# Transformer layer on eight cores: V of the last twelve heads by seven products in a stage of its own, kept in DRAM

## The chip, the cores and the metric

The kernel runs on the 8 cores of one Trainium2 chip, as one program without communication between cores. Each core works on its own half of the query rows of one of four sequences: two cores share a sequence, and each computes K and V for all 2048 tokens of it. The metric is the device time of the slowest core, in microseconds. A core has TensorE (matmuls, results go to the eight banks of PSUM), VectorE, ScalarE, GpSimd and SyncE (which only issues transfers here), each with its own instruction stream; they wait for each other on semaphores.

## What is computed

One layer: attention with a norm ahead of it, then a feed-forward part with a norm ahead of it. The scores above the diagonal are set to zero before the softmax, not to minus infinity, so every query also takes part of V's later rows (the kernel adds these by sums over blocks, the "suffix" tiles).

```
x = x + attn(layernorm(x));  x = x + ffn(layernorm(x))        # x: 4 x 2048 x 2048, f32
attn: q = x@Wq, k = x@Wk, v = x@Wv, 16 heads of 128
      scores = (q . k) * tril(ones);  softmax(scores / 2048**0.5) . v;  out @ Wo
ffn:  quantized rows; x13 = xq @ w13.T (2 x 5632 columns); relu(x1)**2 * x3
      rms norm, quantized rows, @ w2.T
```

## The kernel before

All matmuls take bf16 and sum in f32. A core holds the normalised and transposed input `lnx` in SBUF (16 chunks of 128 features x 2048 tokens) through the whole attention. 

**Norm stage.** Blocks of 128 tokens, b = 0 to 15. Per block: VectorE takes statistics (L1099, L1101), ScalarE a square root (L967), VectorE the reciprocal (L1104) and a shift (L1106, one column, both tensor inputs are columns in SBUF), ScalarE normalises the block to `xhat` (L971, counted by a_xh), TensorE transposes it (L671, counted by p_t), and VectorE copies the result from PSUM to `lnx` (L1092, counted by v_ev). TensorE computes the V tile of four heads (group 0) for the block as soon as it is there (L604, 16 matmuls with the block of `lnx` as the stationary side and 512 columns of weights as the moving one), and some K and Q tiles of head 0 between them (L613). `PRE` is the table of this order; five matmuls before the end of a block's tiles come the transposes of the next block. On VectorE the order per block is: statistics, shift, copy of the block before.

**Attention.** Per head 12 steps (`STEPS`: a block of keys i and a range of queries lo to hi within a half). TensorE runs, for step k: the scores of the next step (two matmuls, L724 and L726), a number of matmuls from a stream of projections, and the PV matmuls of this step (L756). ScalarE takes the exponential (L992) after VectorE's mask (L1184); GpSimd and VectorE sum the columns (L472 to L483, L1138, L1140); the sums are split in a high and a low part (GpSimd L504, L506 for half 0, VectorE L1149, L1151 for half 1) and spread by TensorE (`sums`, L653 and L654), for half 0 in step 7 of the head, for half 1 in step 1 of the next.

The stream is the table `MAIN`: for each head the remaining K tiles, and the K and Q tiles of the next head; for heads 0 to 11 also four V tiles of the next group of four heads; in every fourth head a suffix tile "S" of 56 matmuls of 8 columns (L625, 14 pieces of 4). A tile is 16 matmuls of 512 columns. So a head takes 160 matmuls (with V) or 96 (without) from the stream, spread over its steps by `fill_counts`. V goes to two buffers: `vt[0]` for groups 0 and 2, `vt[1]` for 1 and 3, and its weights to one buffer `wv`, which GpSimd's queue loads again whenever a group is done.

**After it.** The output projection (L787), the second norm, the feed-forward part. Its first matrix product runs for 38 of 44 slabs by Strassen's seven products over 2 x 2 quarters (`PRODUCTS`, L888; four results come out of seven half-size products plus sums on VectorE, GpSimd and ScalarE), the second one plainly (L929).

Of the kernel before, what the change touches and what calls it, by code (L numbers as in the profile page):

```python
# [7 lines left out]
F32 = mybir.dt.float32  # L8
# [13 lines left out]
NB = T // 128  # L22
# [42 lines left out]
TILES = [x for seg in PRE for x in seg] + [x for m in MAIN for x in m]  # L65
# [59 lines left out]

FT = [(0, 0), (1, 0), (0, 1), (1, 1)]
# [25 lines left out]
def build_program():  # L152
# [166 lines left out]
    v_xq = sem("v_xq")  # L319
    v_xs = sem("v_xs")  # L320
# [22 lines left out]
    p_m = sem("p_m")  # L343
    p_st = sem("p_st")
# [35 lines left out]

    blk = es.enter_context(nc.Block())
# [3 lines left out]
    def sync_program(sy):  # L385
# [5 lines left out]

        sy.wait_ge(p_pj, last_index("K", H - 2) + 1)
# [37 lines left out]
    def gpsimd_program(g):  # L430
# [156 lines left out]
    def tensor_program(t):  # L587
        def project(n):
# [3 lines left out]
            if n >= NPRE:  # L592
                t.wait_ge(a_pj, CLEARED[TILES[n - 2]])
            elif n >= 4:
                t.wait_ge(a_pj, CLEARED[TILES[n - 4]])
            if kind == "V":
                if a > 0:
                    t.wait_ge(d_wv, 16 * a)
                for c in range(DC):
# [128 lines left out]

# [800 lines left out]
```

## Time and profile before

| | us |
|---|---|
| median of 3 runs | 1719.65 (1719.52 to 1720.66) |
| the profiled execution | 1717.97 |
| its span on the slowest core | 1716.4 (cores 1713.3 to 1716.4) |
| norm stage | 0 to 109.7 |
| attention | 109.7 to 746 |
| output projection and second norm | 746 to 860 |
| feed-forward, first product | 860 to 1407 |
| feed-forward, second product | 1407 to 1716 |

The granted clock of TensorE was 1.000 of its full speed on seven cores and 0.999 on core 4, the one whose trace is shown. A matmul's duration in the trace (379 ns at 512 columns) holds its way through the array; matmuls overlap, and what counts is how far apart they start. A bracket at a row's end is the idle time of the engine before it and what ended it.

### The profile page before, as it was taken

To read this page: it belongs to the slowest core of one execution; us is meant where nothing else is said; L and a number is where in the kernel's file an instruction comes from. 1 tells how busy PE (TensorE), PEld (TensorE's weight loads), DVE (VectorE), ACT (ScalarE), POOL (GpSimd) and SP (SyncE) were. 2 spreads that over 40 slices of the span, in tenths; PEclk is the share of its full clock that TensorE was granted. 3 is DMA by queue.
4 is the path that set the end of the run, shared out by engine and by line. 5 is a ranking of instruction groups with operands and counts; after the bars stand their busy time and mean duration, and the time that the engine had idled before them with its cause. 6 is when DMAs were issued, how large, how long until landed. Compare 5 with 4: busy or idle time off the path is not lost.

```text
span 1716.4 us, 26629 instructions; the slowest of 8 cores (1713.3 to 1716.4 us)
## 1 busy us (share of the span) xinstructions
PE 1698.8 (99%) x8510; PEld 795.2 (46%) x8510; DVE 987.7 (58%) x1534; ACT 509.2 (30%) x760; POOL 497.3 (29%) x521
## 2 busy tenths in 40 slices
PE   8999999999999999999999999999999999999999
PEld 4454444444444444444444444444444444444444
DVE  5734444444444456778887767676767569651001
ACT  3543333333333334422124444444343320000000
POOL 2023444344434446530023333333333320000000
PEclk9999999999999999999999999999999999999999
DMA  9821114111311136096245454544445649389121
GB/s 226 271 50 25 25 26 74 26 26 25 64 36 26 26 56 118 26 181 212 99 96 101 75 99 78 95 84 90 89 84 94 120 74 173 132 140 188 66 74 49
DMA packets 27206, 155.06 MB, mean 90 GB/s; under 512 B 3264, under 2 KB 3520, under 8 KB 12480
## 3 DMA queue, kind: packets, MB, share of 16 engines
q0 software_dynamic: 14832, 118.53, 37.0%
q1 hardware_dynamic: 12096, 34.30, 5.7%
q8 instruction: 74, 1.21, 0.3%
q10 hardware_dynamic: 144, 0.52, 0.1%
q14 instruction: 60, 0.49, 0.1%
HBM read 239.36 MB, written 16.78 MB: 149 GB/s over the span
## 4 chain that ended last, share of the span: by engine, by line
PE 92%; DMA 3%; DVE 2%; issue 1%; ACT 1%; DVEq 1%; POOL 0%; ACTq 0%; POOLq 0%
PE PS L888 26%; PE PS L613 19%; PE PS L929 18%; PE PS L604 11%; PE PS L787 5%; PE PS L835 4%; PE PS L756 3%; PE PS L724 2%; PE PS L726 2%; DMA wo<-wo 2%; DVE bst L1099 1%; PE PS L857 1%; DMA xin<-xt 1%; DMA slab<-w 1%; PE PS L772 0%
## 5 line engine op out<-in xcount | busy, mean ns | idle before, releaser
L613 PE MATMUL PS<-lnx,wqk 128*128 128x512 bf16 x1536 | 352.9, 379 | 0.0
L929 PE MATMUL PS<-w2s,arena 128*128 128x512 bf16 x1408 | 304.4, 379 | 0.0
L604 PE MATMUL PS<-wv_sb,lnx 128*128 128x512 bf16 x1024 | 236.8, 380 | 4.2 <-DVE lnx L1092 4.2
L613 PEld LDWEIGHTS PS<-lnx,wqk 128*128 128x128 bf16 x1536 | 149.3, 98 | 170.3
L929 PEld LDWEIGHTS PS<-w2s,arena 128*128 128x128 bf16 x1408 | 137.8, 98 | 166.2 <-issue 0.6
L472 POOL TENSOR_TENSOR csum<-csum,eb 128x512 f32<-128x512 f32 (+3 forms) x112 | 121.0, 1080 | 232.6 <-ACT eb L992 231.0
L992 ACT ACTIVATE eb<-PS 128x1024 bf16<-128x1024 f32 x192 | 154.4, 807 | 50.0 <-DVE PS L1184 40.8
L535 POOL TENSOR_TENSOR sqacc<-sqacc,sq 128x512 f32<-128x512 f32 x86 | 112.4, 1307 | 169.4 <-ACT sq L1013 162.9
L604 PEld LDWEIGHTS PS<-wv_sb,lnx 128*128 128x128 bf16 x1024 | 98.8, 98 | 118.3 <-issue 9.6
L1184 DVE TENSOR_TENSOR PS<-PS,masks_sb 128x256 f32<-128x256 f32 x128 | 54.3, 425 | 154.0 <-PE PS L726 153.8
L1286 DVE TENSOR_TENSOR arena<-PS,rt 128x512 bf16<-128x512 f32 x88 | 60.8, 691 | 134.6 <-ACT rt L1022 92.1
L888 PE MATMUL PS<-xs,slab 128*128 128x512 bf16 x608 | 137.4, 379 | 0.0
L888 PE MATMUL PS<-xqfm,ws 128*128 128x512 bf16 x608 | 137.4, 379 | 0.0
L888 PE MATMUL PS<-xqfm,slab 128*128 128x512 bf16 x608 | 137.4, 379 | 0.0
L1166 DVE RECIPROCAL rz<-PS 128x256 f32<-128x256 f32 x64 | 112.5, 1758 | 37.7 <-PE PS L654 33.2
L1401 DVE SCALAR_TENSOR_TENSOR ot<-PS,cols,ot 128x512 f32<-128x512 f32 x32 | 24.0, 751 | 179.7 <-PE PS L929 179.7
L1138 DVE TENSOR_TENSOR csum<-csum,eb 128x512 f32<-128x512 f32 x64 | 62.9, 983 | 84.1 <-ACT eb L992 80.4
L787 PE MATMUL PS<-wo,att 128*128 128x512 bf16 x482 | 105.6, 379 | 1.6 <-DMA wo<-wo 0.7
L550 POOL TENSOR_TENSOR msum<-m5s,msum 128x512 f32<-128x512 f32 x38 | 51.6, 1359 | 166.8 <-ACT msum L1052 166.8
L756 PE MATMUL PS<-eb,vt 128*128 128x512 bf16 (+3 forms) x384 | 93.7, 326 | 0.9 <-ACT eb L992 0.8
L1013 ACT ACTIVATE sq<-arena 128x512 f32<-128x512 bf16 x88 | 55.3, 628 | 126.8 <-DVE arena L1286 126.8
L888 PEld LDWEIGHTS PS<-xqfm,slab 128*128 128x128 bf16 x608 | 59.4, 98 | 71.9 <-issue 0.4
(146 smaller groups left out, 1969.0 us busy)
## 6 DMA issues: line engine op xcount, KB each, us to landing
slab<-w POOLq DMA_DIRECT2D x44, 1024.0 KB, 9.1
w2s<-w POOLq DMA_DIRECT2D x16, 1408.0 KB, 21.6
wqk<-wqk POOLq DMA_DIRECT2D x16, 1024.0 KB, 10.4
xin<-xt POOLq DMA_DIRECT2D x15, 1024.0 KB, 27.1
wo<-wo POOLq DMA_DIRECT2D x4, 2048.0 KB, 16.7
x1s<-xt SPq DMA_DIRECT2D x8, 1024.0 KB, 6.0
x1sp<-x1s SPq DMA_DIRECT2D x8, 1024.0 KB, 4.7
ot<-x1sp SPq DMA_DIRECT2D x32, 256.0 KB, 7.2
```

Source lines behind the costliest of these rows:

```text
L472: g.tensor_tensor(a, a, e[:, 512:512 + w], op=ADD).then_inc(g_sum2, 1)
L535: g.tensor_tensor(acc, acc, sq[t % 2][:], op=ADD).then_inc(g_acc, 1)
L604: ins = t.matmul(bank(pb), lnx[:, c * T + b * 128:c * T + b * 128 + 128], wv[:, c * 512:c * 512 + 512], start=(c == 0), stop=(c == DC - 1))
L613: ins = t.matmul(bank(pb), wqk[a % 2][:, w0 + c * 128:w0 + c * 128 + 128], lnx[:, c * T + b * 512:c * T + b * 512 + 512], start=(c == 0), ...
L756: ins = t.matmul(PS[:, (4 + half) * 512 + o0:(4 + half) * 512 + o0 + w], vb[:, (x * NQB + i) * 512 + hh * 128:(x * NQB + i) * 512 + hh * 1 ...
L787: ins = t.matmul(bank(wo_bank(n)), att[:, c * TQ + tc * 128:c * TQ + tc * 128 + 128], wo[e][:, c * 512:c * 512 + 512], start=(c == 0), sto ...
L835: ins = t.matmul(bank(b0 + x), slab[slab_of(fb)][:, x * D + c * 128:x * D + c * 128 + 128], xqfm[:, hf * 8192 + c * 512:hf * 8192 + c * 51 ...
L888: ins = t.matmul(out, wgt[:, c * 128:c * 128 + 128], act[:, c * 512:c * 512 + 512], start=(c == 0 and m in (1, 2, 5)), stop=(c == DC // 2 ...
L929: ins = t.matmul(bank(b), arena[:, f * TQ + hf * 512 + j * 128:f * TQ + hf * 512 + j * 128 + 128], w2s[slot][:, (f % 11) * 512:(f % 11) * ...
L992: s.activation(dst, src, AF.Exp, scale=ISC).then_inc(a_exp, 1)
L1138: v.tensor_tensor(a, a, e[:, 0:hi - lo], op=ADD).then_inc(v_sum, 1)
L1166: ins = v.reciprocal(rz[half][:, piece * 256:piece * 256 + 256], PS[:, (4 + half) * 512 + piece * 256:(4 + half) * 512 + piece * 256 + 256])
```

## The change

V of groups 1 to 3 (heads 4 to 15) leaves the stream and is computed between norm stage and attention, in 12 steps n. A step takes 512 tokens (two quarters of 256) and one group's 512 weight columns (two quarters of 256), over both halves of the 2048 features, and computes them with seven products of 16 matmuls of 256 columns: the stationary side is 128 tokens of a token form, the moving side 256 weight columns. 

- A token form is a sum or difference of two quarters of `lnx` (128x2048 bf16, read in 8 runs of 256): forms 1, 5, 2, 6, 7 per step, products 3 and 4 take `lnx` itself. GpSimd makes forms 6, 1, 5, 2 of step 0 and all forms 7; VectorE makes the others. 
- Weight sums (five operations of 128x2048 per group) are VectorE's. The weights get a second buffer `wvb` for groups 1 and 3; group 2 goes to `wv`.
- Partial products are combined in PSUM: ScalarE copies two of them out, GpSimd adds these (`nsum`), VectorE forms two differences and adds them in PSUM.
- ScalarE clears four banks per step to bf16, and SyncE stores each to a new DRAM tensor `vsp`; three reads of 2 MB bring V back to `vt[1]`, `vt[0]`, `vt[1]` at the start of attention and after the PV steps of heads 3 and 7.
- K tile 1 of head 0 (`MID`) is computed after the stage's products but two; these two stand behind it. The stream of heads 0 to 11 has no V tile any more, and scores of even and odd steps change banks.

```diff
+MID = [("K", 0, 1)]
 for _h in range(H):
-    m = [("K", _h, 1)]
+    m = [("K", _h, 1)] if _h > 0 else []
 ...
-        if _h // 4 < 3:
-            m += [("V", _h // 4 + 1, b) for b in range(4 * (_h % 4), 4 * (_h % 4) + 4)]
+VPROD = strassen_order(NSV) + [(6, NSV - 1), (7, NSV - 1)]      # NSV = 12
+def strassen_order(count):
+    for s in range(count):
+        order += [(1, s), (5, s), (2, s)]
+        if s >= 1:
+            order += [(6, s - 1), (7, s - 1)]
+        order += [(3, s), (4, s)]
 # GpSimd, behind its last load of the norm stage
+        g.wait_ge(v_ev, 8)
+        token_form(6, 0)
+        g.wait_ge(a_xh, 9)
+        token_form(1, 0)
+        g.wait_ge(a_xh, 10)
+        token_form(5, 0)
+        g.wait_ge(a_xh, 11)
+        token_form(2, 0)
+        g.wait_ge(a_xh, 13)
+        g.dma_start(wvb[:], wv_d[1]).then_inc(d_wvg[0], 16)
+        g.wait_ge(p_t, 2 * NB - 2)
+        token_form(7, 0)
         g.wait_ge(p_pj, last_index("V", 0) + 1)
-        g.dma_start(wv[:], wv_d[1]).then_inc(d_wv, 16)
+        g.dma_start(wv[:], wv_d[2]).then_inc(d_wvg[1], 16)
+        for n in range(NSV):
 ...
+                token_form(7, n)
+            g.wait_ge(a_n5, n + 1)
+            g.wait_ge(a_n2, n + 1)
+            g.tensor_tensor(nsum[:], n5s[:], nsum[:], op=ADD).then_inc(g_ns, 1)
 # TensorE, v_product(m, n)
+            for c in range(DC // 2):
+                for j in range(2):
 ...
+                    ins = t.matmul(PS[:, o + j * 256:o + j * 256 + 256], rows, weight(c),
+                                   start=(c == 0 and j == 0 and m in (1, 2, 5)),
+                                   stop=(c == DC // 2 - 1 and j == 1), skip_group_check=True)
+        for m, n in VPROD[:-2]:
+            v_product(m, n)
         t.wait_ge(a_pj, NPRE)
         scores(0, 0)
+        for _ in range(UNITS["K"]):
+            next(stream)
+        v_product(*VPROD[-2])
+        v_product(*VPROD[-1])
 # VectorE
+        v_sum1(0)
         evac_t1(NB - 1)
+        v_sums67(0)
+        v_sums34(0)
 ...
+        for n in range(NSV):
+            if n >= 1:
+                v_seed_r(n - 1)
+            if n + 1 < NSV:
+                token_form(1, n + 1)
+                token_form(5, n + 1)
+                token_form(2, n + 1)
 ...
+            if n >= 1:
+                token_form(6, n)
+            v_seed_t(n)
```

On GpSimd's queue, from the last block loads of the norm stage on. Before, the next thing after the load of `wqk` is the load of V weights for group 1 and then the column sums of head 0:

```order
L434 DMA xin7_90<-xt 128x2048 [waits a_xh]
L453 DMA wqk1_63<-wqk 128x4096
L455 DMA wv_sb_61<-wv 128x8192 [waits p_pj]
L478 TENSOR_TENSOR csum0_77<-cnt_71,eb0_74 128x512 [waits a_exp,g_hl]
L483 TENSOR_TENSOR csum0_77<-csum0_77,eb0_74 128x512 [waits g_sum]
L481 TENSOR_TENSOR csum0_77<-csum0_77,eb1_75 128x384 [waits a_exp,g_sum]
L483 TENSOR_TENSOR csum0_77<-csum0_77,eb1_75 128x384 [waits g_sum]
```

Now (`tok` followed by product and buffer are the token forms, `nsum` the sum of two partial products):

```order
L542 DMA wqk1_63<-wqk 128x4096
L546 TENSOR_TENSOR tok60_80<-lnx_57 128x2048 [waits v_ev]
L546 TENSOR_TENSOR tok10_72<-lnx_57 128x2048 [waits a_xh]
L546 TENSOR_TENSOR tok50_74<-lnx_57 128x2048 [waits a_xh]
L546 TENSOR_TENSOR tok20_76<-lnx_57 128x2048 [waits a_xh]
L558 DMA wvb_71<-wv 128x8192 [waits a_xh]
L546 TENSOR_TENSOR tok70_78<-lnx_57 128x2048 [waits p_t]
L562 DMA wv_sb_61<-wv 128x8192 [waits p_pj]
L576 TENSOR_TENSOR nsum_85<-n5s_84,nsum_85 128x512 [waits a_n5,a_n2]
```

Five sums of 128x2048 have come between the loads, released by the progress of the norm stage.

On VectorE, the end of the norm stage. Before, the copies of blocks 14 and 15 close it (x4) and the mask of the first scores follows:

```order
87 L1099 BN_STATS bst_53<-xin_90 128x6 x4
88 L1101 BN_AGGR cols<-bst_53 128x2
89 L1104 RECIPROCAL cols<-cols 128x1
90 L1106 SCALAR_TENSOR_TENSOR cols<-cols 128x1
91 L1092 COPY lnx<-PS 128x8x128 x4
92 L1124 TENSOR_TENSOR nw_51<-nw_sb 128x44
93 L1184 TENSOR_TENSOR PS<-PS,masks_sb 128x2x128 x4
```

Now (`vs` are weight sums, line numbers are those of the changed kernel; L1323 is the shift that was L1106):

```order
90 L1323 SCALAR_TENSOR_TENSOR cols<-cols 128x1
91 L1309 COPY lnx<-PS 128x8x128 x2
92 L1347 TENSOR_TENSOR vs_81<-wvb 128x2048
93 L1309 COPY lnx<-PS 128x8x128 x2
94 L1355 TENSOR_TENSOR vs_82<-wvb 128x2048
95 L1356 TENSOR_TENSOR vs_82<-wvb 128x2048
96 L1364 TENSOR_TENSOR wvb<-wvb 128x8x256
97 L1365 TENSOR_TENSOR wvb<-wvb 128x8x256
98 L1398 TENSOR_TENSOR nw_51<-nw_sb 128x44
99 L1377 TENSOR_TENSOR tok_73<-lnx 128x2048
```

The first weight sum stands between the copies of blocks 14 and 15, and four more and the forms of step 1 behind them.

On TensorE, the end of the new stage (after product 4 of the last step):

```order
348 L848 MATMUL PS<-qf_64,kf_66 128x512 [waits a_pj,a_v]
349 L850 MATMUL PS<-qf_64,kf_66 128x512
350 L732 MATMUL PS<-lnx,wqk_62 128x512 [waits a_pj,a_v,d_wqk0]
351 L732 MATMUL PS<-lnx,wqk_62 128x512 x15
352 L892 MATMUL PS<-vs_82,tok_80 128x256 [waits v_vs67,v_nseedt,v_tok]
353 L892 MATMUL PS<-vs_82,tok_80 128x256 x15
354 L892 MATMUL PS<-vs_82,tok_79 128x256 [waits v_vs67,v_nseedr,g_tok]
355 L892 MATMUL PS<-vs_82,tok_79 128x256 x15
356 L747 MATMUL PS<-ind,vt_59 128x8 [waits a_pj,a_v]
357 L747 MATMUL PS<-ind,vt_59 128x8 x23
358 L848 MATMUL PS<-qf_64,kf_66 128x384 [waits a_v]
```

The first scores and a K tile have come ahead of the last two products, and the scores of step 1 behind 24 small matmuls of the suffix tile.

## Rows read from the trace of the kernel before

**Rows 1.** The page: its first line and TensorE's busy time (x instructions).
```profile
span 1716.4 us, 26629 instructions; the slowest of 8 cores (1713.3 to 1716.4 us)
...
PE 1698.8 (99%) x8510; PEld 795.2 (46%) x8510; DVE 987.7 (58%) x1534; ACT 509.2 (30%) x760; POOL 497.3 (29%) x521
```

**Rows 2.** The chain in order of time: start, us, engine and line, count.
```profile
910.80 435.28 PE PS L888 x2016
```

**Rows 3.** Timeline of TensorE: start us, us, engine, line, operation, out<-in, columns, count.
```profile
50.53 1.06 PE L671 MATMUL PS<-identb,xhat 128*128 128x128 bf16 x16
...
51.42 1.24 PE L613 MATMUL PS<-lnx,wqk 128*128 128x512 bf16 x5
...
657.53 0.27 PE L726 MATMUL PS<-qf,kf 128*128 128x256 bf16 x1
...
657.64 0.59 PE L613 MATMUL PS<-lnx,wqk 128*128 128x512 bf16 x2
```

**Rows 4.** Timeline of VectorE, ScalarE and GpSimd in the norm stage, same columns.
```profile
60.16 0.54 POOL L453 DMA_DIRECT2D wqk<-wqk  x1
...
61.52 0.16 DVE L1106 SCALAR_TENSOR_TENSOR cols<-cols 128x1 f32<-128x1 f32 x1
...
61.84 2.09 ACT L971 ACTIVATE xhat<-xin,cols 128x2048 bf16<-128x2048 f32 x1 [0.65 <-DVE cols L1106]
...
66.36 0.16 DVE L1106 SCALAR_TENSOR_TENSOR cols<-cols 128x1 f32<-128x1 f32 x1
...
73.84 0.16 DVE L1106 SCALAR_TENSOR_TENSOR cols<-cols 128x1 f32<-128x1 f32 x1
...
100.68 0.16 DVE L1106 SCALAR_TENSOR_TENSOR cols<-cols 128x1 f32<-128x1 f32 x1
```

**Rows 5.** Timeline of TensorE in the norm stage and at the first scores.
```profile
62.57 3.61 PE L604 MATMUL PS<-wv_sb,lnx 128*128 128x512 bf16 x16 [0.33 <-DVE lnx L1092]
...
99.26 1.06 PE L671 MATMUL PS<-identb,xhat 128*128 128x128 bf16 x16
...
110.63 0.38 PE L724 MATMUL PS<-qf,kf 128*128 128x512 bf16 x1 [0.94 <-ACT vt L951]
```

**Rows 6.** Timeline of GpSimd and VectorE in heads 13 and 14.
```profile
696.56 1.42 POOL L483 TENSOR_TENSOR csum<-csum,eb 128x512 f32<-128x512 f32 x1
...
696.89 0.42 DVE L1184 TENSOR_TENSOR PS<-PS,masks_sb 128x256 f32<-128x256 f32 x1
...
706.59 1.16 POOL L472 TENSOR_TENSOR csum<-csum,eb 128x512 f32<-128x512 f32 x1
...
706.66 1.62 DVE L1138 TENSOR_TENSOR csum<-csum,eb 128x512 f32<-128x512 f32 x1
```

**Rows 7.** Groups by line and shape: count, busy us, mean ns of one, idle.
```profile
L506 POOL TENSOR_TENSOR zlo<-csum,zhi 128x512 bf16<-128x512 f32 x16 | 18.7, 1172 | 2.3
...
L472 POOL TENSOR_TENSOR csum<-csum,eb 128x128 f32<-128x128 f32 x16 | 6.8, 427 | 35.4 <-ACT eb L992 35.3
...
L1324 DVE TENSOR_TENSOR mdif<-PS,msum 128x512 f32<-128x512 f32 x38 | 25.9, 681 | 0.0
...
L1299 DVE TENSOR_TENSOR xs<-xqfm 128x4096 bf16<-128x4096 bf16 x1 | 2.3, 2279 | 0.0
```

**Rows 8.** VectorE's line L1138: ns at least, median and most.
```profile
L1138 DVE TENSOR_TENSOR csum<-csum,eb x64: 691/694/2048, 127.4 to 741.9; 128x512 f32<-128x512 f32 x64
```

**Rows 9.** Timeline of TensorE: sums of heads 2, 3, 13 and 14 (half 0).
```profile
228.45 0.38 PE L653 MATMUL PS<-zhi,onesb 128*128 128x512 bf16 x1
...
271.64 0.38 PE L653 MATMUL PS<-zhi,onesb 128*128 128x512 bf16 x1
...
683.89 0.38 PE L653 MATMUL PS<-zhi,onesb 128*128 128x512 bf16 x1
...
713.59 0.38 PE L653 MATMUL PS<-zhi,onesb 128*128 128x512 bf16 x1
```

**Rows 10.** Transfers: issuer, count, KB each, us from issue to landing.
```profile
wv_sb<-wv POOLq DMA_DIRECT2D x3, 2048.0 KB, 16.2
```

More of the change, by code:

```diff
@@ L289, in build_program @@
     g_ms = sem("g_ms")
+    g_tok = sem("g_tok")
+    g_ns = sem("g_ns")
     a_sd = sem("a_sd")
@@ L379, in bank_of, with v_weights, v_bank, v_cleared @@
         return 4 * (s % 2) + {"P": 0, "Q": 1, "R": 2, "T": 3}[kind]
+    def v_weights(n):
+        return wv if n // 4 == 1 else wvb
+    def v_bank(kind, n):
+        return 4 * ((n + 1) % 2) + {"P": 0, "Q": 1, "R": 2, "T": 3}[kind]
+    def v_cleared(kind, n):
+        return 4 * n + {"P": 1, "Q": 2, "T": 3, "R": 4}[kind]
+    lnx4 = lnx[:].rearrange("p (c w) -> p c w", w=T)
+    def quarter(q, n):
+        rows, half = divmod(q, 2)
+        b = 4 * (n % 4) + 2 * rows
+        return lnx4[:, 8 * half:8 * half + 8, b * 128:b * 128 + 256]
+    TOKEN_FORM = {1: (0, 3, ADD), 5: (0, 1, ADD), 2: (2, 3, ADD), 6: (2, 0, SUB), 7: (1, 3, SUB)}
+    def form_of(m, n):
+        return tok[m, 0 if m == 6 else n % 2]
+    def as_quarter(x):
+        return x.rearrange("p (c w) -> p c w", w=256)
     blk = es.enter_context(nc.Block())
@@ L390, in sync_program @@
         sy.dma_start(nw[:], nw_d[:]).then_inc(d_const, 16)
+        for n in range(NSV):
+            for kind in "PQTR":
+                b = 4 * (n % 4) + (0 if kind in "PR" else 2)
+                side = 0 if kind in "RQ" else 128
+                rows = vsp_d[n // 4][:, b * 256:b * 256 + 512].rearrange("p (j w) -> p j w", w=256)
+                sy.wait_ge(a_v, v_cleared(kind, n))
+                sy.dma_start(rows[:, :, side:side + 128],
+                             stage[kind][:].bitcast(F32).rearrange("p (j w) -> p j w", w=128)
+                             ).then_inc(d_vs[kind], 16)
+        for kind in "PQTR":
+            sy.wait_ge(d_vs[kind], 16 * NSV)
+        sy.wait_ge(p_v, len(VPROD))
+        sy.dma_start(vt[1][:].bitcast(F32), vsp_d[0]).then_inc(d_vt[0], 16)
+        for g in range(2, 4):
+            sy.wait_ge(p_pv, 4 * (g - 1) * NS)
+            sy.dma_start(vt[g % 2][:].bitcast(F32), vsp_d[g - 1]).then_inc(d_vt[g - 1], 16)
         sy.wait_ge(p_pj, last_index("K", H - 2) + 1)
@@ L736, in tensor_program @@
                 half = lo // 512
+                sooner = min(6, fill_counts(h)[k]) if K == 0 else 0
+                for _ in range(sooner):
+                    next(stream)
                 if K + 1 < H * NS:
                     scores((K + 1) // NS, (K + 1) % NS)
-                for _ in range(fill_counts(h)[k]):
+                for _ in range(fill_counts(h)[k] - sooner):
                     next(stream)
@@ L975, in scalar_program, with clear_v, exponentials @@
                     evacuate(x)
-        for h in range(H):
-            for k, (i, lo, hi) in enumerate(STEPS):
+        def clear_v(kind, n):
+            if kind == "P":
+                s.wait_ge(v_ndif, n + 1)
+            elif kind == "Q":
+                s.wait_ge(v_ndifr, n + 1)
+            else:
+                s.wait_ge(p_v, VM[(6 if kind == "T" else 7, n)])
+            if n >= 1:
+                s.wait_ge(d_vs[kind], 16 * n)
+            s.activation(stage[kind][:], bank(v_bank(kind, n)), AF.Copy).then_inc(a_v, 1)
+        for n in range(NSV):
+            if n >= 1:
+                clear_v("P", n - 1)
+                clear_v("Q", n - 1)
+            s.wait_ge(p_v, VM[(5, n)])
+            if n >= 1:
+                s.wait_ge(g_ns, n)
+            s.activation(n5s[:], bank(v_bank("P", n)), AF.Copy).then_inc(a_n5, 1)
+            s.wait_ge(p_v, VM[(2, n)])
+            if n >= 1:
+                s.wait_ge(v_nseedr, n)
+            s.activation(nsum[:], bank(v_bank("Q", n)), AF.Copy).then_inc(a_n2, 1)
+            if n >= 1:
+                clear_v("T", n - 1)
+                clear_v("R", n - 1)
+        clear_v("P", NSV - 1)
+        clear_v("Q", NSV - 1)
+        def exponentials(h, k):
+                i, lo, hi = STEPS[k]
                 K = h * NS + k
@@ L1126, in column_sums @@
+        v_seed_r(NSV - 1)
         def column_sums(h, k):
@@ L1145, in high_low @@
             v.wait_ge(g_sum2, acc_count(h * NS + NS, 1))
+            if h == 0:
+                for kind in "PQTR":
+                    v.wait_ge(d_vs[kind], 16 * NSV)
             v.drain()
```

193 lines of the change are left out of this document (170 added, 23 removed).

## The prediction

> **What bounds the kernel now.** Read three views in this order. The page's busy times come first: TensorE is busy for 1698.8 of 1716.4 us [rows 1]. Matmul ends overlap in that number, so the second thing to read is spacing: in the feed-forward part, already done by seven products, 2016 matmuls of 512 columns stand in 435.28 us, 215.9 ns each [rows 2]. The third is the timeline of the attention: between the sums of head 2 and those of head 3 lie 43.19 us [rows 9]. By count, a head has 160 matmuls of 512 columns from its stream (64 of them V), 34.5 us, and 8.7 us of its own (scores, PV and column sums: 28 matmuls 512 wide, and eight each of 384, 256 and 128): 43.2. So the heads that carry V have no gap. TensorE's instruction count and columns set the time there, and what is taken off them is gained if nothing else becomes late. Only the norm stage is different: there V tiles wait for VectorE's copy of the transposed block, 0.33 us before the tile at 62.57 [rows 5].
>
> **Part 1, TensorE work.** Removed: V of groups 1 to 3, 3 x 16 tiles x 16 matmuls = 768 at 215.9 ns [rows 2] = 165.8 us. Added: 12 steps x 7 products x 16 = 1344 matmuls of 256 columns, each with its own weight load. The trace has no long run of that width, so it is bounded by two rows: a pair 256 wide starts 0.11 us apart (657.53 and 657.64), and 16 transposes of 128 columns, each with a new weight load, take 51.42 - 50.53 = 0.89 us, 55.6 ns each [rows 3]. The line through 55.6 at 128 columns and 215.9 at 512 gives 109.0 ns at 256, so 146.5 us, with 0.2 for the one matmul of ones. Part 1 gives 165.8 - 146.7 = 19.1 us. It is all on the path, being TensorE's own time. Break-even would be 123 ns per matmul.
> The row shows 55.6 ns for 128 columns in a row. The Trainium skill (TensorE: Matmul & The Clock Gate, section "Back-to-back issue gap") states about 81 ns for a 128-wide stream of loads and matmuls; by that, some 25 ns more would stand on every narrow matmul and the stage would lose 34 us more. The row decides against it, the transposes being only a short run.
>
> **Part 2, the heads without V.** Heads 0 to 11 lose 64 matmuls each and become like heads 13 and 14, which the trace has. From the sums of head 13 to those of head 14 are 29.70 us [rows 9]; by count it is 96 x 0.2159 + 8.66 = 29.39. So 0.3 us per head is lost, at the sums of the head before, whose high and low parts VectorE finishes late. Between heads 14 and 15, and into a head with the suffix tile, steps are longer and such a stall need not occur. About 7 of the 12 head changes are of the short kind: 2.2 us, bounds 0 and 12 x 0.31 = 3.7. I take 2.2.
>
> **Part 3, the norm stage.** This is where the change puts new work in front of old. GpSimd gets five token forms of 128x2048 there: (6,0) right behind its last load, (1,0), (5,0), (2,0) as block 8, 9, 10 is normalised (their waits on a_xh), and (7,0) after the transposes of block 14. Each one is priced from GpSimd's additions, 1172 ns at 512 and 427 ns at 128 columns: 1.94 ns a column, so 4.15 us at 2048 [rows 7]. Bounds: 3.6 if two bf16 inputs are lighter than one, 5.5 to 6 if the strided reading of lnx costs a third more; no row here reads strided. 4.15 is the value of the nearest rows.
> Nothing waits for GpSimd here. But an addition on GpSimd and an operation on VectorE with two inputs in SBUF exclude each other: VectorE's at 706.66 took 1.62 us [rows 6] where its median is 0.694 [rows 8], because GpSimd's ran from 706.59 to 707.75. VectorE's mask with an input in PSUM took its usual 0.42 at 696.89 while GpSimd ran [rows 6]. In the norm stage VectorE has one operation of the first kind per block, tiny but on the path: L1106 (0.16 us, the two inputs are columns of statistics), before the block's normalisation and before the copy that TensorE waits for.
> The SBUF page of the Trainium skill (SBUF — State Buffer, section "Who interferes with whom") says the same: two SBUF inputs against a GpSimd instruction that reads SBUF, whoever comes second fully blocks; a single-input operation outside the two-port modes doesn't. By it the statistics and the PSUM copies go free; without its second half, rival C below would be likelier.
> Now the times [rows 4, 5], with b the block that L1106 belongs to:
> (6,0) runs 60.70 to 64.85; L1106 of block 8 was at 61.52 and ends at 65.0, not 61.68: 3.3 us, and the V tile of 62.57 with it.
> (1,0) starts when block 8 is normalised (61.84 + 2.09 = 63.93 before); the next L1106 comes 2.43 later (66.36): held by 4.15 - 2.43 = 1.7. TensorE's transposes and K/Q tile give slack there, so this only moves block 9's normalisation.
> (5,0) starts at the end of block 9's normalisation, before at 66.36 + 0.32 + 2.09 = 68.77, now at 68.77 + 3.3 + 1.7 = 73.8, and ends 77.9; L1106 of block 10 was at 73.84, now due at 77.1: 0.8.
> (2,0) is as (1,0), but without that slack: 1.7.
> (7,0) starts after the transposes of block 14 (99.26 + 1.06 = 100.32) and L1106 of block 15 comes at 100.68: 0.36 behind. Held until 104.5: 3.8. If GpSimd is later than VectorE here, this term is nothing.
> Sum 3.3 + 0.8 + 1.7 + 3.8 = 9.6 us lost on the path. Each us of a form's length counts five times in it.
> The weights of the first step are issued when block 12 is normalised, three blocks of some 5 us ahead of block 15's L1106, and land 16.2 us later [rows 10]. VectorE's sum of them (1.2 us) stands ahead of its copy of block 15, which isn't wanted before some 4 us after that L1106: done 2.7 us after it, so nothing. If the load takes 2 us more, it costs the 1 us beyond.
>
> **Part 4, both ends of the new stage.** The scores of head 0 waited 0.94 us for ScalarE's copy of V [rows 5]. Now products follow the last V tile: -0.9. At the far end the scores of step 1 wait for bank R, which ScalarE clears after product 7 (about 0.8 us), while TensorE has six pieces of the suffix tile, 0.6 us: +0.3.
>
> **Part 5, inside the stage (hidden).** A step is 112 x 0.109 = 12.2 us. VectorE: four forms of 2048 columns at 1.2 us (4096 take 2.28), four sums of PSUM at 0.69 [rows 7], a share of 1.5 for weight sums: 9.1. GpSimd: 4.15 + 1.3. ScalarE: six copies at 0.6. Each form is made a step ahead. A form held by GpSimd (up to 4.2 us) still comes at least 2 us before its product; if this cover fails, each miss costs a part of 4 us. The 48 stores and three reads of vsp are on SyncE's queue with more than 10 us of slack each; the queue's next load is needed at the end of attention. Nothing.
>
> **Sum.** -19.1 + 2.2 + 9.6 - 0.9 + 0.3 = -7.9 us. The profiled execution took 1717.97 (span 1716.4), which gives 1710.1; the median of the runs before is 1719.65, 1.7 higher, and gives 1711.8. I say 1712.
>
> **Rivals.**
> A, the forecast: chance 0.60, 1706 to 1717 (forms from 3.6 to 5.1 us; without the (7,0) collision 1708).
> B, VectorE isn't held in the norm stage, because a one-column operation passes. No row has one during GpSimd's work; for it speaks its size, against it that its inputs are of the kind that was held. Loss 0: -7.9 - 9.6 = -17.5, 1702. Chance 0.18.
> C, slower or level: GpSimd's forms cost more in the norm stage, because lnx is read in runs of 256 (no such row), or because the statistics and copies are held too. Five forms that stop VectorE wholly cost at most 5 x 4.15 = 20.8 instead of 9.6: 1723. At more than 5.7 us a form the gain is gone, from 6.4 us on it is slower by over 0.2%: at 7 us, 9.6 + 14 = 24 and 1726. Chance 0.14.
> D, the stage isn't dense: narrow matmuls at 116 ns instead of 109 lose 9.4 us, or VectorE is late for the products. For it: nowhere here is a long run at 256. Then 1721. At the page's 81 ns for 128 columns it would be 1746. Chance 0.08.
>
> **How the numbers follow.** Within 0.2% means within 3.4 us, about what a measurement of this kernel tells from no change. Faster by more: nearly all of A with 0.53, B 0.18, little of C and D 0.03: 0.74. Same: A 0.06, C and D 0.10: 0.16. Slower: 0.10. The range reaches from B's value to level, 1701.5 to 1719.5; it leaves out the slower parts of C and D.
>
> **What would show it.** Right: L1106 (under its new line number) shows five long operations of 1.0 to 4.0 us between 61 and 105 us, as GpSimd's forms run, and V tiles wait for the copy of lnx some 3 us at 62 and 102; the last V tile ends near 119 instead of 109.7; 1344 matmuls stand in about 147 us; heads 1 to 11 are 29.4 to 29.7 us apart. Wrong: L1106 stays at 0.16 (B), forms of GpSimd over 5 us or long statistics (C), matmuls of the stage more than 112 ns apart or waits in it on v_tok, g_tok or the seeds (D).

## The result, and the profile after

| | before | changed |
|---|---|---|
| median of the runs | 1719.99 us (1719.37 to 1720.8) | 1725.07 us |
| ratio | | 1.0026, 95% interval 1.0017 to 1.0035 |
| span of the profiled execution, slowest core | 1716.4 us | 1723.5 us |
| spans of the eight cores | 1713.3 to 1716.4 us | 1714.9 to 1723.5 us |

In three of the changed kernel's eleven runs one die was granted a lower clock; the ratios here and below leave such runs out, the medians do not. The change makes the kernel slower by a quarter of a per cent (the interval lies wholly above 1), where 0.4% faster was forecast. TensorE did get less work: the page of the changed kernel shows it 12.3 us less busy than in [rows 1], with 577 more matmuls in the record.

```profile
span 1723.5 us, 28387 instructions; the slowest of 8 cores (1714.9 to 1723.5 us)
...
PE 1686.5 (98%) x9087; PEld 851.2 (49%) x9087; DVE 1148.9 (67%) x1641; ACT 526.4 (31%) x784; POOL 575.1 (33%) x549
```

**The stage's pace** is as in Part 1. The chain of work of core 5, in order of time (start, us, what), has 448 matmuls of the products in a row: 48.92 / 448 = 109.2 ns each, against the 109.0 worked out from [rows 3] and [rows 2].

```profile
122.21 0.22 PE PS L859
122.43 48.92 PE PS L892 x448
```

**The norm stage.** L1106 of before is L1323 now, V's matmul L604 is L723, GpSimd's form is L546. The timeline of core 5 answers to [rows 4, 5]:

```profile
60.84 4.08 POOL L546 TENSOR_TENSOR tok<-lnx 128x2048 bf16<-128x2048 bf16 x1
...
61.66 3.29 DVE L1323 SCALAR_TENSOR_TENSOR cols<-cols 128x1 f32<-128x1 f32 x1
...
65.80 6.31 PE L723 MATMUL PS<-wv_sb,lnx 128*128 128x512 bf16 x16 [3.43 <-DVE lnx L1309]
...
87.25 2.53 PE L723 MATMUL PS<-wv_sb,lnx 128*128 128x512 bf16 x11 [1.92 <-DVE lnx L1309]
...
108.00 4.04 POOL L546 TENSOR_TENSOR tok<-lnx 128x2048 bf16<-128x2048 bf16 x1 [13.43 <-PE PS L793]
...
108.20 3.85 DVE L1323 SCALAR_TENSOR_TENSOR cols<-cols 128x1 f32<-128x1 f32 x1
...
112.90 3.89 PE L723 MATMUL PS<-wv_sb,lnx 128*128 128x512 bf16 x11 [3.99 <-DVE lnx L1309]
```

The rows show two things. The shift (0.16 us before) is held until GpSimd's form ends, and TensorE waits 3.43, 1.92 and 3.99 us instead of 0.33 each: 8.4 us. And behind the first and the third wait the same matmuls are slow: 16 take 6.31 us where [rows 5] has 3.61, 11 take 3.89 where those at 87.25 take 2.53. That is 2.7 + 1.4 = 4.1 us more, and the granted clock says why. In the view by stretches (busy us of each engine, then PEclk, DMA share, GB/s) it is 0.72 and 0.86 of full speed on average, a mixture of 1.2 and 2.4 GHz, where it was 1.00 between:

```profile
60.00:72.00 12.00, 8.57 (x40) 3.63 (x39) 10.13 (x13) 3.62 (x5) 8.97 (x4) 0.72 0.99 327
72.00:84.00 12.00, 11.98 (x91) 6.69 (x90) 8.13 (x16) 5.64 (x7) 5.74 (x2) 1.00 0.72 158
...
108.00:120.00 12.00, 8.01 (x44) 3.67 (x42) 8.96 (x9) 3.18 (x3) 4.03 (x1) 0.86 0.00 0
```

How much is lost behind the same wait differs from core to core: behind the first, 16 matmuls take 4.98 to 6.51 us; behind the third, 11 take 3.86 to 4.85 us on seven cores and 2.54, full speed, on core 7.

**The new stage** isn't dense. TensorE stands on all eight cores 1.1 to 4.1 us before product 1 of step 6 (near 195 us), and on cores 3, 5 and 7, where that wait was shortest (1.1 to 2.8 us), it stands another 4.7 to 6.0 us before product 1 of step 8. Core 5's timeline of TensorE, ScalarE, GpSimd and VectorE:

```profile
194.06 0.60 ACT L1165 ACTIVATE stageR<-PS 128x512 bf16<-128x512 f32 x1 [6.25 <-DMA vsp<-stageR]
...
195.02 1.91 PE L892 MATMUL PS<-vs,tok 128*128 128x256 bf16 x16 [2.72 <-ACT stageR L1165]
...
213.54 2.31 POOL L576 TENSOR_TENSOR nsum<-n5s,nsum 128x512 f32<-128x512 f32 x1 [4.96 <-ACT nsum L1178]
216.28 4.55 POOL L546 TENSOR_TENSOR tok<-lnx 128x2048 bf16<-128x2048 bf16 x1 [0.44 <-PE PS L892]
...
216.85 5.07 DVE L1364 TENSOR_TENSOR wvb<-wvb 128x2048 bf16<-128x2048 bf16 x1
...
222.97 1.21 DVE L1347 TENSOR_TENSOR vs<-wvb 128x2048 bf16<-128x2048 bf16 x1
...
224.53 3.26 PE L892 MATMUL PS<-vs,tok 128*128 128x256 bf16 x16 [4.90 <-DVE vs L1347]
227.59 4.01 PE L892 MATMUL PS<-wvb,tok 128*128 128x256 bf16 x32
```

The first wait comes from a store. ScalarE can't clear bank R into stageR until the store of the step before has landed. (On core 1 the view names VectorE's form as what ended TensorE's wait. But TensorE starts 0.96 us after ScalarE begins the clearing there, 195.12 and 196.08, as it does on core 5, 194.06 and 195.02: it is the same wait.) The view of the transfers (issuer, count, KB each, us from issue to landing), taken for the stretches in which each is issued, shows the stores of R, P, Q and T issued at 177.4, 184.3, 185.7 and 187.9 behind the third weight load of 177.1:

```profile
wvb<-wv POOLq DMA_DIRECT2D x1, 2048.0 KB, 16.7
vsp<-stageR SPq DMA_DIRECT2D x1, 128.0 KB, 16.6
...
vsp<-stageP SPq DMA_DIRECT2D x1, 128.0 KB, 9.9
...
vsp<-stageQ SPq DMA_DIRECT2D x1, 128.0 KB, 8.7
...
vsp<-stageT SPq DMA_DIRECT2D x1, 128.0 KB, 6.8
```

All four land between 194.0 and 194.7, when the load is done (193.8), though they are another queue's; the median store takes 1.8 us. What the two queues moved from 187.0 to 188.5 us (packets, MB, share of the engines), the load's queue first:

```profile
q0 software_dynamic: 12, 0.20, 87.3%
q1 hardware_dynamic: 12, 0.01, 2.0%
```

They move packet for packet, but a packet of the load is some 16 KB and one of a store some 0.5 KB. From 180 to 191 us the load's queue moved 111 packets and the stores' queue 111. A store has 272 (13056 for the 48 stores), so the four have 1088; the other 977 moved between 191.0 and 194.8 us, when the load had next to nothing left.

The second wait is the exclusion of the norm stage again: the weight difference L1364, alone 1.2 us, is held by GpSimd's form for product 7, and two sums of weights stand behind it. The same sums for the group before, four steps earlier, made TensorE wait on no core; there the difference took its 1.2 us. After it the clock is low again (16 matmuls 3.26 instead of 1.91 us, 32 in 4.01 instead of 3.66: 1.7 us).

**The whole, slowest core against slowest core** (core 5 after, core 4 before). Up to the first product or score: 122.3 against 110.6, +11.7. From there to the output projection: 628.5 against 635.6, -7.1, which is -19.1 (Part 1), +0.3 (the scores of step 1), +7.6 of waits, +1.7 of slow matmuls and +2.4 that is left over, put down to the heads without V. From there to the end +2.5. Together +7.1, the difference of the spans. That last +2.5 grows with how late a core is: on core 5, 4.7 us behind core 4 of the same run at the last two loads of wo, these take 16.8 and 30.1 us where core 4's take 14.5 and 27.9, and TensorE waits 1.5 us for wo and 2.3 us for ws in the feed-forward part. Why a late core's load is slower wasn't tried.

### The profile page after: what moved, and what is told of

Its sections match the earlier page's. It is cut to its first block, busy times and chain, and to the rows that moved or that the text cites. A ratio compares the mean times of both kernels' runs of the same rounds, so it can differ in the third digit from the quotient of the medians.

```text
span 1723.5 us, 28387 instructions; the slowest of 8 cores (1714.9 to 1723.5 us)
## 1 busy us (share of the span) xinstructions
PE 1686.5 (98%) x9087; PEld 851.2 (49%) x9087; DVE 1148.9 (67%) x1641; ACT 526.4 (31%) x784; POOL 575.1 (33%) x549
## 4 chain that ended last, share of the span: by engine, by line
PE 86%; DMA 5%; DVE 4%; issue 2%; POOL 1%; DVEq 1%; ACT 1%; ACTq 0%; POOLq 0%
PE PS L1067 25%; PE PS L732 18%; PE PS L1108 18%; PE PS L892 6%; PE PS L966 5%; PE PS L1014 4%; PE PS L935 3%; DMA xin<-xt 2%; DMA wo<-wo 2%; PE PS L848 2%; PE PS L850 2%; DVE tok L1377 1%; DMA wvb<-wv 1%; DVE bst L1316 1%; PE PS L723 1%
## 5 line engine op out<-in xcount | busy, mean ns | idle before, releaser
L732 PE MATMUL PS<-lnx,wqk 128*128 128x512 bf16 x1536 | 361.9, 379 | 0.0
L732 PEld LDWEIGHTS PS<-lnx,wqk 128*128 128x128 bf16 x1536 | 148.7, 98 | 163.4
L654 POOL TENSOR_TENSOR sqacc<-sqacc,sq 128x512 f32<-128x512 f32 x86 | 112.2, 1304 | 172.1 <-ACT sq L1230 161.3
L594 POOL TENSOR_TENSOR csum<-csum,eb 128x512 f32<-128x512 f32 (+3 forms) x112 | 115.1, 1028 | 115.4 <-ACT eb L1200 111.4
L1067 PEld LDWEIGHTS PS<-xs,slab 128*128 128x128 bf16 x608 | 59.5, 98 | 71.7
L1067 PEld LDWEIGHTS PS<-xqfm,ws 128*128 128x128 bf16 x608 | 59.5, 98 | 71.7
L1428 DVE TENSOR_TENSOR csum<-csum,eb 128x512 f32<-128x512 f32 x64 | 70.4, 1101 | 24.9 <-ACT eb L1200 20.3
```

The costliest lines, as they stand in the source:

```text
L594: g.tensor_tensor(a, a, e[:, 512:512 + w], op=ADD).then_inc(g_sum2, 1)
L654: g.tensor_tensor(acc, acc, sq[t % 2][:], op=ADD).then_inc(g_acc, 1)
L732: ins = t.matmul(bank(pb), wqk[a % 2][:, w0 + c * 128:w0 + c * 128 + 128], lnx[:, c * T + b * 512:c * T + b * 512 + 512], start=(c == 0), ...
L1067: ins = t.matmul(out, wgt[:, c * 128:c * 128 + 128], act[:, c * 512:c * 512 + 512], start=(c == 0 and m in (1, 2, 5)), stop=(c == DC // 2 ...
L1428: v.tensor_tensor(a, a, e[:, 0:hi - lo], op=ADD).then_inc(v_sum, 1)
```

## The experiments

Theory: three separate losses. L, GpSimd and VectorE exclude each other, in the norm stage by the shift and in the stage by the forms for product 7; C, the clock falls behind long waits; S, stores wait behind the weight load. Rivals: forms too dear, too much work on VectorE, traffic, or one loss that only shows in several places.

| run | ratio to before | 95% interval |
|---|---|---|
| the changed kernel | 1.0026 | 1.0017 to 1.0035 |
| shift with one input | 0.9956 | 0.9940 to 0.9971 |
| GpSimd's forms in four pieces | 0.9991 | 0.9981 to 1.0002 |
| third load left out | 1.0040 | 1.0024 to 1.0056 |
| forms 7 of the stage by VectorE | 1.0016 | 1.0005 to 1.0026 |
| before, with five additions | 1.0079 | 1.0060 to 1.0099 |
| before, without V of twelve heads | 0.9064 | 0.9049 to 0.9080 |
| shift + forms 7 | 0.9952 | 0.9935 to 0.9969 |
| shift + forms 7 + load in pieces | 0.9912 | 0.9892 to 0.9931 |
| shift + pieces | 0.9965 | 0.9951 to 0.9979 |
| forms 7 + pieces | 0.9978 | 0.9968 to 0.9989 |
| before, shift with one input | 1.0002 | 0.9992 to 1.0013 |
| TensorE kept busy in the waits | 1.0007 | 0.9998 to 1.0017 |

**1. The shift with one tensor input.**

```diff
-            return v.scalar_tensor_tensor(nmr[i], mv[i][:, 0:1], -1.0, rstd[i], op0=MUL, op1=MUL)
+            return v.tensor_scalar(nmr[i], mv[i][:, 0:1], rstd[i], -1.0, op0=MUL, op1=MUL)
```

> The changed kernel, but the shift of the first norm (minus mean times 1/deviation, 128x1, VectorE) is made by an operation with one tensor input from SBUF and the other as a per-partition scalar; the result is the same. Theory (two SBUF tensors against a GpSimd addition exclude each other): the shift takes about 0.1 us in all 16 blocks, TensorE's three waits in the norm stage (3.4, 1.9 and 4.0 us after 65, 87 and 112 us) shrink to some 0.3 us, and with them the slower V matmuls behind them (2.7 and 1.4 us); the last V tile ends near 110 instead of 122 us, time 1725 - 12 = 1713. Rival 1 (a scalar from SBUF counts as a second input, or every VectorE operation is held): shifts of 1.8 to 3.9 us stay, time 1725. Rival 2 (the slow V matmuls are not a result of the waits): waits gone, slow matmuls stay, 1717.

1711.27 us. The ratio is 0.0070 below the changed kernel's, 12 us of 1719. Core 5's timeline: the shift runs through GpSimd's forms, which take no longer either.

```profile
60.43 12.31 POOL L546 TENSOR_TENSOR tok<-lnx 128x2048 bf16<-128x2048 bf16 x3
...
61.22 0.21 DVE L1323 TENSOR_SCALAR cols<-cols 128x1 f32<-128x1 f32 x1
...
62.28 3.61 PE L723 MATMUL PS<-wv_sb,lnx 128*128 128x512 bf16 x16 [0.35 <-DVE lnx L1309]
```

The wait at 62 us is 0.35, the matmuls are at full speed, products start at 109.9 us. So the norm stage's loss hangs on this one-column operation. The edit changes its kind together with its inputs; that the inputs are what counts is argued from L1364, an operation of yet another kind with two tensor inputs, which was held as well. The Trainium skill (SBUF — State Buffer, section "Who interferes with whom") has it so: at most one SBUF input outside the two-port modes doesn't contend; this row agrees, 0.21 us in the midst of a form. The stage keeps its waits.

**2. GpSimd's forms in four pieces.**

```diff
-            g.tensor_tensor(as_quarter(form_of(m, n)[:]), quarter(a, n), quarter(b, n),
-                            op=op).then_inc(g_tok, 1)
+            out, x, y = as_quarter(form_of(m, n)[:]), quarter(a, n), quarter(b, n)
+            for c in range(0, 8, 2):
+                ins = g.tensor_tensor(out[:, c:c + 2, :], x[:, c:c + 2, :], y[:, c:c + 2, :], op=op)
+            ins.then_inc(g_tok, 1)
```

> The changed kernel, with each of GpSimd's token forms (128x2048, 4.06 us) made by four instructions of 512 columns. Theory (a hold lasts as long as the one GpSimd instruction, VectorE gets its turn between two): the shift is held at most 1.2 us, the waits in the norm stage fall from 9.3 to 2 or 3 us and the slow matmuls with them, VectorE's forms in the stage are 1.2 to 2.4 us each instead of up to 5; time 1714 to 1718. Rival (GpSimd takes the port again before VectorE gets it): shifts of 3.5 to 4.5 us stay, and the forms get dearer by their fixed cost, 1726 to 1728.

1716.76 us: 6 us better than the change by the ratios (0.0035), a little less than expected. Core 5's timeline shows both theories at work in turn:

```profile
61.29 4.49 POOL L548 TENSOR_TENSOR tok<-lnx 128x512 bf16<-128x512 bf16 x4
...
62.11 3.70 DVE L1325 SCALAR_TENSOR_TENSOR cols<-cols 128x1 f32<-128x1 f32 x1
...
68.19 4.48 POOL L548 TENSOR_TENSOR tok<-lnx 128x512 bf16<-128x512 bf16 x4 [2.41 <-ACT xhat L1152]
...
70.45 1.13 DVE L1325 SCALAR_TENSOR_TENSOR cols<-cols 128x1 f32<-128x1 f32 x1
```

At 62.11 the shift is passed over until the last of the four pieces is done; at 70.45 it gets in between two pieces, after 1.1 us. The wait of 3.4 us is 3.8, that of 4.0 becomes 1.1; the one at 224 us is gone on every core, the one at 195 stays. Pieces give VectorE a chance, not a right.

**3. The third load reduced to 64 columns (V of the last four heads is left wrong).**

```diff
-                g.dma_start(wvb[:], wv_d[3]).then_inc(d_wvg[2], 16)
+                g.dma_start(wvb[:, 0:64], wv_d[3][:, 0:64]).then_inc(d_wvg[2], 16)
```

> The changed kernel, but the 2 MB load of the third weight group inside the stage moves 64 columns only (V of the last four heads is computed from other weights: its output is not the reference's). Theory (the small store of R behind that load lands 16.6 instead of 1.8 us after its issue, ScalarE's next copy into that buffer waits, and TensorE stands before product 1 of step 6): all stores land in about 1.8 us, the wait near 195 us (1.1 to 4.1 us over the cores) is gone, gain 1 to 3 us by how much of it the next stall takes over: 1722 to 1724. Rival (the wait comes from VectorE and GpSimd holding each other, the store being a bystander): the wait stays, 1725.

1725.53 us: no gain at all. The wait near 195 us is gone on all cores, as S has it, and on all of them stand 1.55 us near 210 and 5.97 us near 224 instead, both for VectorE. Core 5's timeline:

```profile
211.83 3.65 PE L892 MATMUL PS<-vs,tok 128*128 128x256 bf16 x32 [1.56 <-DVE PS L1385]
...
224.95 3.57 PE L892 MATMUL PS<-vs,tok 128*128 128x256 bf16 x16 [5.97 <-DVE vs L1347]
```

The store stall gave VectorE time to catch up; without it the second loss comes in full. A single edit that takes away a real stall thus reads as nothing.

**4. The stage's forms for product 7 by VectorE.**

```diff
-POOL_FORMS = [(6, 0), (1, 0), (5, 0), (2, 0)] + [(7, _n) for _n in range(NSV)]
+POOL_FORMS = [(6, 0), (1, 0), (5, 0), (2, 0), (7, 0)]
...
-        DVE_FORMS += [(6, _n)]
+        DVE_FORMS += [(6, _n), (7, _n)]
```

> The changed kernel, with the eleven GpSimd forms inside the stage (for product 7) made by VectorE, behind its form for product 6. Theory (in the stage VectorE loses its time to being held by GpSimd's 4 to 5 us forms): VectorE's forms take 1.2 us each instead of 1.73, its work of a step is 10.3 of 12.2 us, the stall near 223 us (4.7 to 6.0 us on three cores) is gone, the one near 195 stays: 1721 to 1723. Rival (VectorE becomes the bound with five forms a step): stalls of 1 to 2 us in many steps, stage of 165 us and more, 1730.

1721.65 us, by the ratio 0.0010 below the changed kernel, with intervals that overlap. The wait at 224 us is gone on all cores; that at 195 stays (1.2 to 4.5 us). VectorE does more and is busy less. Its groups (count, busy us, mean ns, idle before), first the changed kernel's:

```profile
L1377 DVE TENSOR_TENSOR tok<-lnx 128x2048 bf16<-128x2048 bf16 x44 | 74.0, 1727 | 12.7 <-PE PS L892 12.7
```

and this one's, eleven forms more in 7 us less:

```profile
L1370 DVE TENSOR_TENSOR tok<-lnx 128x2048 bf16<-128x2048 bf16 x55 | 66.6, 1260 | 20.4 <-PE PS L885 20.4
```

So the rival (VectorE the bound) falls.

**5. Before, with the five additions.** In the norm stage of before GpSimd does them into a place that nobody reads:

```diff
+        g.wait_ge(v_ev, 8)
+        token_form(2, 0, SUB)
+        g.wait_ge(a_xh, 9)
+        g.wait_ge(g_tok, 1)
+        token_form(0, 3, ADD)
...
+        g.wait_ge(p_t, 2 * NB - 2)
+        g.wait_ge(g_tok, 4)
+        token_form(1, 3, SUB)
```

> The kernel before, unchanged but for GpSimd: at the five points of the norm stage where the changed kernel makes token forms it does the same five additions (128x2048), into a place that nobody reads. Theory (the norm stage's loss comes from these additions alone, by way of the held shift and the slower matmuls behind each wait): 8.4 us of waits and 4.1 us of clock, end of V at about 122 instead of 110 us, whole kernel 12.5 us slower than before. Rival (the weight load, VectorE's weight sum or the longer chain behind them take a part): 4 to 9 us slower.

1732.63 us, +13.6 us by the ratio (10 to 17), where 12.5 was expected. The waits on core 0 are 3.42, 1.98 and 4.04 us:

```profile
60.53 4.08 POOL L459 TENSOR_TENSOR tokx<-lnx 128x2048 bf16<-128x2048 bf16 x1
...
61.34 3.29 DVE L1132 SCALAR_TENSOR_TENSOR cols<-cols 128x1 f32<-128x1 f32 x1
...
65.48 4.80 PE L630 MATMUL PS<-wv_sb,lnx 128*128 128x512 bf16 x15 [3.42 <-DVE lnx L1118]
```

The additions alone make the norm stage's loss; loads and weight sums have no part in it.

**6. Before, without V of the last twelve heads.** Its main cut:

```diff
-        if _h // 4 < 3:
-            m += [("V", _h // 4 + 1, b) for b in range(4 * (_h % 4), 4 * (_h % 4) + 4)]
```

> The kernel before without V of the last twelve heads: 48 tiles (768 matmuls of 512 columns) and their three loads are left out, and the heads read V of the first four (the output is not the reference's). Theory (the heads are then as dense as heads 13 and 14, at most 0.3 us lost at a head change): 768 x 215.9 = 165.8 us less and 2.4 us given back, 163.4 us faster. Rival (without V tiles ScalarE or the weight loads become late in some heads): 3 to 8 us given back, 158 to 163 us faster.

1557.56 us, by the ratio 160.9 us faster (158.1 to 163.5), by the medians 161.3. The expectation, 163.4, lies at the interval's edge: some 4.5 us are given back and not 2.4. On core 0, 3.6 of it lies between the first scores and the output projection, 0.8 in one wait of the first head, for the exponentials, which the changed kernel with its rearranged handover doesn't have. For the changed kernel the sum above gives 2.4.

**7 and 8. The edits together.** Shift and forms 7; then also the third load in four pieces, each behind a product:

```diff
-                g.dma_start(wvb[:], wv_d[3]).then_inc(d_wvg[2], 16)
+                for q in range(2):
+                    g.wait_ge(p_v, VM[[(7, 3), (4, 4)][q]])
+                    g.dma_start(wvb[:, q * 2048:q * 2048 + 2048],
+                                wv_d[3][:, q * 2048:q * 2048 + 2048]).then_inc(d_wvg[2], 16)
...
+            if n == 5:
+                for q in range(2, 4):
+                    g.wait_ge(p_v, VM[[(2, 5), (7, 4)][q - 2]])
...
```

> The changed kernel with both edits tried alone before: the shift with one tensor input, and the forms for product 7 inside the stage by VectorE. Theory (two separate losses, and a third that stays: the store of R behind the third weight load): no held shift, no stall on the weight sums, but one wait of 1 to 4.5 us near 183 us; 1720 - 19.1 - 0.9 + 0.3 + 2.4 = 1702.7 and the wait of the worst core, 1705 to 1707. Rival (the edits share one loss, as the stalls in the stage did: a core with more of the first had less of the second): no better than the shift alone, 1711.

> As the run before it in this list (shift with one tensor input, product 7's forms by VectorE), and the third weight load inside the stage is issued in four pieces of 2048 columns, each behind a product (7 of step 3, 4 of step 4, 2 of step 5, 7 of step 4). Theory (a store waits behind what of the load is queued, so at most a piece): stores of R land in under 6 us, no wait over 0.5 us in the stage, stage of 151.6 us, time 1703. Rival (the store is slowed by the traffic itself and not by its place in the queue): waits of 1 to 4 us stay near 183 us or come at other places, 1705 to 1707.

Without pieces 1710.47 us, hardly better than the shift alone and 4 us worse than expected: the store stall stays (0.8 to 4.6 us), and the cores it hits hardest lose more at wo and ws (cores 0 and 5 are 7.5 us apart at the stage's end and 10.8 at the end of the kernel). With pieces 1703.72 us, against 1703 expected: 0.9912, 15 us faster than before and 20 faster than the changed kernel. The chain of core 5 has no wait left from the first product to the last but two, 143.23 / 1312 = 109.2 ns:

```profile
111.21 143.23 PE PS L893 x1312
```

A store now waits for little more than the piece that it is behind. Transfers issued at 165 to 167 us:

```profile
wvb<-wv POOLq DMA_DIRECT2D x1, 512.0 KB, 5.7
vsp<-stageR SPq DMA_DIRECT2D x1, 128.0 KB, 5.8
```

The longest store on core 5 takes 8.6 us, against 17.9 without pieces, more than the 6 expected. The bytes are the same, so their amount isn't the cause. The load's packets have become smaller too, 4 KB, and again there is one of the stores for each (81 and 81 from 168 to 170 us); how much the smaller packets do and how much the later issue of the pieces was not tried apart.

**9 and 10. One edit taken back from the best.**

> The best version so far (1703.7 us) with one of its three edits taken back: the forms for product 7 in the stage are GpSimd's again; the shift with one tensor input and the load in four pieces stay. Theory (GpSimd's form and VectorE's sums and forms hold each other, a debt of its own that the store stall only hides on some cores): one wait of 4.5 to 6 us near 212 us on all eight cores, 1709 to 1711. Rival (that stall is a consequence of the late store): no wait, 1704.

> The best version so far with the shift of the first norm taken back to two tensor inputs; forms by VectorE and the load in pieces stay. Theory: the norm stage loses its 12.5 us as in the changed kernel and nothing else comes, the stage is 151.6 us on all cores, 1716. Rival (losses overlap): 1710 or less.

Forms 7 back to GpSimd: 1714.07 us, 9 us worse by the ratio (0.0053), more than the 5 to 7 expected, since besides 6.0 us at 212 another 1.5 us stand near 200, and slow matmuls follow (16 in 3.57, 32 in 4.47 us). Core 5's timeline, where a form of GpSimd began at 202.85:

```profile
203.89 5.07 DVE L1372 TENSOR_TENSOR wvb<-wvb 128x2048 bf16<-128x2048 bf16 x1
...
211.57 3.57 PE L900 MATMUL PS<-vs,tok 128*128 128x256 bf16 x16 [6.04 <-DVE vs L1355]
```

It is no better than the shift alone (0.9956): the same masking as in run 3. Two-input shift back: 1716.19 us, as expected (1716), 11 us worse (0.0066).

**11. Before, with the one-input shift.** The edit of run 1 in before.

> The kernel before with the shift of the first norm made with one tensor input, and nothing else. Both theories: GpSimd makes no addition in the norm stage there, so the shift isn't held (0.16 us) and the time is that of before within 0.1%. If it is faster, a part of what the edit gave the changed kernel isn't the held shift.

1720.61 us, 1.0002: no change, as expected. What it gives the changed kernel is the hold, and the comparison of the best version with before is fair.

**12. TensorE kept busy in the waits.** Useless matmuls into the bank that the tile then overwrites; the waits themselves stay:

```diff
             if kind == "V":
+                for c in range({7: 15, 10: 8, 14: 17}.get(b, 0)):
+                    t.matmul(bank(pb), lnx[:, (c % DC) * T:(c % DC) * T + 128],
+                             wv[:, (c % DC) * 512:(c % DC) * 512 + 512], start=True, stop=True)
```

> The changed kernel, where TensorE no longer stands idle in the three waits of the norm stage: ahead of the V tiles of blocks 7, 10 and 14 it multiplies 15, 8 and 17 times 512 columns (3.24, 1.73 and 3.67 us at 215.9 ns) into the tile's bank, which the tile then overwrites. Theory (the granted clock fell after 65 and 112 us because the engine had stood in a wait; the loss is 4.1 us on top of the waits): the granted clock stays at 1.0 from 55 us to the end of the norm stage, the 16 matmuls behind the first wait take 3.6 instead of 6.3 us, those behind the third 2.5 instead of 3.9; V ends near 118 instead of 122 us, time 1721. Rival (the clock falls for another reason, as the load or the hour of the kernel): the extra work changes nothing or costs up to 1 us, 1725 to 1726.

1719.18 us, 0.0019 below the changed kernel: 3 us back for 40 useless matmuls. Core 5's timeline, and its stretch from 60 to 72 us, which answers to the 0.72 above:

```profile
61.79 3.40 PE L719 MATMUL PS<-wv_sb,lnx 128*128 128x512 bf16 x15
65.39 3.61 PE L726 MATMUL PS<-wv_sb,lnx 128*128 128x512 bf16 x16 [0.21 <-DVE lnx L1312]
```

```profile
60.00:72.00 12.00, 11.79 (x78) 6.02 (x75) 9.79 (x14) 4.02 (x5) 8.57 (x3) 1.00 1.00 338
```

The tile starts as late as before and takes 3.61 instead of 6.31 us; products start at 118.5 instead of 122.3. The clock's loss is a result of the idle wait, not of the time or the load. But a wait doesn't always bring it: on cores 1 to 3 in run 3 and core 0 in run 10 the 16 matmuls behind a wait of 3.4 us take 3.61.

## Why the prediction was wrong

**Part 1** held: 109.2 ns for 109.0, and the 25 ns a matmul more, which the 81 ns for 128 columns of the Trainium skill (TensorE: Matmul & The Clock Gate, section "Back-to-back issue gap") would have brought, weren't there over 1312 matmuls in a row.

**Part 2** was 2.4 us for 2.2, as what the sum over the slowest cores leaves over. The sign named for it, 29.4 to 29.7 us between heads, held for half of them; around the suffix tile they stand up to 30.35 us apart. Run 6 gives back up to 4.5, in a kernel whose first head is arranged otherwise.

**Part 3**, the holds, came nearly as worked out: shifts of 3.29, 1.82, 1.78 and 3.85 us for 3.3, 1.7, 1.7 and 3.8, forms of 4.06 us for 4.15. The term of 0.8 was nothing on core 5, where the slow matmuls had put off the transposes that VectorE waits for; in run 3, on core 1, whose matmuls were not slow, this shift takes 0.79 us and TensorE waits 0.61. Waits of 8.4 us for 9.6. Missing from the part is what a wait leaves behind: 4.1 us of half-speed matmuls. The prediction had rows only behind waits of 0.33 and 0.94 us, and put no price on a longer one. Run 12 shows the term by itself. Rival B (a one-column operation passes) fell.

**Part 4** held: 0.31 us at the far end, and nothing in place of the 0.94.

**Part 5** is the step that failed: "Each form is made a step ahead. A form held by GpSimd (up to 4.2 us) still comes at least 2 us before its product", and the stores "with more than 10 us of slack each. Nothing." The count of VectorE's work (9.1 us of 12.2) was an average over steps. It was not the forms but the weight sums that came late. They fall in two steps of each group; in step 7 GpSimd's form stretches the first of three from 1.2 to 5.07 us, and product 1 wants the last of them in the next step: 4.7 to 6.0 us late. The price of a miss was named (a part of 4 us) and not put into the sum. For the stores a slack of more than 10 us is enough at the 1.8 us of a quiet queue, but a 2 MB load stands in the middle of the stage, and the store behind it took 16.6 us. In their place core 5 has 7.6 us of waits and 1.7 of clock.

**Not in any part:** 2.5 us after attention on the slowest core. The time is that of the slowest core, and a spread made early (4.7 us) grows later.

Added up for the slowest core: -7.9 forecast, +3.0 up to the first product (4.1 of clock, less 1.2 of shorter waits), +9.5 in the stage and attention, +2.5 after: +7.1. The result came out at the times of rivals C and D, but not by C (the forms took 4.06 us in the norm stage, and the statistics weren't held); of D, narrow matmuls were not slower, and its other half, VectorE late for the products, is one of the two stage losses and had only 0.08.

That the forecast's direction failed on removable costs is shown by run 8: with all three losses out, 1703.7, near the 1702 of rival B.

## What to carry to other kernels

Where GpSimd gets large work beside a chain that is already tight, look for every operation of VectorE with two SBUF tensors in that chain, however small, and give it one input or an operand as a scalar; what is moved from GpSimd to VectorE may make VectorE less busy. Cost a wait of TensorE of several us with the slow matmuls behind it, and check a stage with periodic extra work step by step, not on average. Put big loads in pieces where small stores are awaited, and when undoing one stall gains nothing, look which other stall it had covered before calling it harmless.

## What the runs showed of the hardware that was not expected

- Stores of 128 KB on SyncE's queue, issued while a 2 MB load of GpSimd's queue was under way, all landed with the load (16.6, 9.9, 8.7, 6.8 us instead of 1.8). The Trainium skill (DMA: Bandwidth & Descriptors, section "Queues, rings and completion order") says that each DMA engine takes turns between the queues it has work for, packet by packet. The trace agrees, with 111 packets of each queue from 180 to 191 us. Taking turns did not bring a small store in early here: its 272 packets passed one for each packet of some 16 KB of the load.
- VectorE's held operation doesn't always get in between two back-to-back instructions of GpSimd: once it waited 3.70 us through three pieces' ends, once 1.13.
- GpSimd waits as well: its 128x512 sum of two inputs (L576) took up to 2.32 us in the stage, beside VectorE's forms, and 1.25 at least.
- The length of a wait alone doesn't tell whether matmuls are slow behind it. In the changed kernel 16 matmuls at full speed (1.91 us) stand behind a wait of 3.81 on core 4, and slow ones (3.25 us) behind one of 2.88 on core 1; in run 5, behind a wait of 1.98, 11 matmuls take 2.53 us on core 0 and 3.63 on core 1.
